# A ring of 64 row tiles, 24 of them in the node rows, and earlier register loads, in four graph attention layers

### What does this kernel compute?

```python
def _gat_layer(x, src, dst, W, a_s, a_d, b, num_nodes):   # 4 heads of 64
    h = (x @ W).reshape(num_nodes, H, F)
    al_s = jnp.einsum('nhf,hf->nh', h, a_s)
    al_d = jnp.einsum('nhf,hf->nh', h, a_d)
    e = jax.nn.leaky_relu(al_s[src] + al_d[dst], 0.2)
    emax = jax.ops.segment_max(e, dst, num_segments=num_nodes)
    ee = jnp.exp(e - emax[dst])
    denom = jax.ops.segment_sum(ee, dst, num_segments=num_nodes)
    alpha = ee / (denom[dst] + 1e-16)
    out = jax.ops.segment_sum(alpha[:, :, None] * h[src], dst, num_segments=num_nodes)
    return out.reshape(num_nodes, H * F) + b
```

### What does the change do?

One-pass layers fetch row tiles into a ring of 64: slots 0 to 39 are the old ones, slots 40 to 63 lie in the node rows `m.he`. The semaphores for landed groups are still ten, and the one-hot matrices keep their ring of 40; so a fetch of group g waits for the products of group g-16 and for the score of the chunk that holds group g-10. VectorE's register loads for a chunk's first 12 tiles move to before its wait for the totals, and the first two pairs are added after the third group is weighed.

```diff
--- before.py
+++ after.py
@@ -49,6 +49,8 @@
 RING = J * K
 KF = 4
 JF = RING // KF
+DEEP = 64
+JD = DEEP // KF
 CH = 24
 RF = (CH + 1) * H1
 KINDS = 7
@@ -1795,6 +1797,13 @@
     return row.rearrange("p (h c) -> p h c", h=H1)
 
 
+def ring_rows(m, t, n):
+
+    at = t % DEEP
+    assert at + n <= (RING if at < RING else DEEP)
+    return m.rows[:, at:at + n, :] if at < RING else m.he[:, at - RING:at - RING + n, :]
+
+
 def first_nodes(m, engine, tile, n):
 
     _, first = m.nc.values_load_multi_w_load_instructions(
@@ -1834,10 +1843,12 @@
     f = m.fz
     m.n.sync.wait(pool, tables)
     for g in range(NG):
+        if g >= JD:
+            pool.wait_ge(f.on_product, NQ * layer + 2 * (g - JD) + 2)
         if g >= JF:
-            pool.wait_ge(f.on_product, NQ * layer + 2 * (g - JF) + 2)
+            pool.wait_ge(f.on_scored, NC * layer + (g - JF) * KF // CH + 1)
         for t in range(g * KF, g * KF + KF):
-            pool.indirect_dma_start(out=m.rows[:, t % RING, :], out_offset=None, in_=m.row_table[:, :],
+            pool.indirect_dma_start(out=ring_rows(m, t, 1)[:, 0, :], out_offset=None, in_=m.row_table[:, :],
                                     in_offset=bass.IndirectOffsetOnAxis(ap=m.src_i[:, t:t + 1], axis=0)
                                     ).then_inc(f.landed[g % JF], 16)
 
@@ -1941,10 +1952,11 @@
         if q >= 4:
             pe.wait_ge(f.on_added, T * layer + 2 * (q - 4) + 2)
         for i in range(2):
-            at = (2 * q + i) % RING
+            t = 2 * q + i
+            row = ring_rows(m, t, 1)[:, 0, :]
             for half in range(2):
                 last = pe.matmul(f.products[q % 4][:, (2 * i + half) * P:(2 * i + half + 1) * P],
-                                 m.rows[:, at, half * P:(half + 1) * P], m.sel[:, at, :], start=True, stop=True)
+                                 row[:, half * P:(half + 1) * P], m.sel[:, t % RING, :], start=True, stop=True)
         last.then_inc(f.on_product, 1)
 
     def ends_to_rows(ends, there, c):
@@ -2007,9 +2019,10 @@
         dve.wait_ge(f.on_ald, NG * layer + (t + n) // KF)
         begin = t
         while begin < t + n:
-            at = begin % RING
-            end = min(t + n, begin + RING - at)
-            step.mark(dve.tensor_tensor(f.scores[:, begin - t:end - t, :], m.rows[:, at:at + end - begin, D:ROWS],
+            at = begin % DEEP
+            end = min(t + n, begin + (RING if at < RING else DEEP) - at)
+            step.mark(dve.tensor_tensor(f.scores[:, begin - t:end - t, :],
+                                        ring_rows(m, begin, end - begin)[:, :, D:ROWS],
                                         f.reached[:, begin - t:end - t, :], ALU.add))
             begin = end
         step.wait()
@@ -2019,8 +2032,8 @@
 
     def weigh(c, g):
 
-        at, t = g % JF * KF, g * KF - CHUNKS[c][0]
-        rows = m.rows[:, at:at + KF, 0:D].rearrange("p k (h d) -> p k h d", h=H1)
+        t = g * KF - CHUNKS[c][0]
+        rows = ring_rows(m, g * KF, KF)[:, :, 0:D].rearrange("p k (h d) -> p k h d", h=H1)
         edges = f.attention[:, c % 2, :, t:t + KF].rearrange("p h k -> p k h")
         dve.tensor_tensor(rows, rows, edges.unsqueeze(3).to_broadcast([P, KF, H1, D // H1]), ALU.mult
                           ).then_inc(f.on_weighed, 1)
@@ -2109,11 +2122,14 @@
         dve.scalar_tensor_tensor(f.total, leads1, f.sum_cols[:, 0:1], f.second, ALU.mult, ALU.add).then_inc(f.on_asked, 1)
         if old:
             add(pairs[11], first)
+        t, n = CHUNKS[c]
+        first = nodes(t, t + min(n, CH // 2))
 
         dve.wait_ge(f.on_answered, answered(layer, c, TOTALS_IN))
         step(dve.tensor_scalar(f.inverse, f.total_back, least, None, guard))
         step(dve.reciprocal(f.inverse, f.inverse))
         step(dve.tensor_tensor(f.attention[:, b].rearrange("p h t -> p (h t)"), f.grown_back, f.inverse, ALU.mult))
+        return first
 
     step.mark(dve.memset(f.flags, 0.0))
     step.mark(dve.memset(f.cells, -BIG))
@@ -2126,9 +2142,8 @@
     late = {}
     for c, (t, n) in enumerate(CHUNKS):
         score(c)
-        soften(c, c > 0, late)
+        first = soften(c, c > 0, late)
         half = min(n, CH // 2)
-        first = nodes(t, t + half)
         if c:
             dve.wait_ge(f.on_added, T * layer + t)
             at = m.acc[:, :, bass.ds(first[t], 1)]
@@ -2136,12 +2151,15 @@
         groups, pairs = list(groups_of(c)), list(pairs_of(c))
         for i in range(min(4, len(groups))):
             weigh(c, groups[i])
-            if i:
-                for q in pairs[2 * i - 2:2 * i]:
+            if i == 2:
+                for q in pairs[0:2]:
+                    add(q, first)
+            elif i == 3:
+                for q in pairs[2:6]:
                     add(q, first)
         if n > half:
             late = nodes(t + half, t + n)
-    for q in pairs[-2:]:
+    for q in pairs:
         add(q, first)
     dve.wait_ge(f.on_added, T * (layer + 1))
```

### Where does the old version spend its time?

How to read it: one execution, slowest core, us unless ns; L and a number is a source line. 1 busy time by engine, 2 the same in 40 slices (tenths; PEclk the granted TensorE clock), 3 DMA queues, 4 the chain that set the end, 5 groups by cost and what they waited for, 6 DMA issues and landing times.

```text
span 6016.1 us, 81294 instructions
## 1 busy us (share of the span) xinstructions
PE 3609.7 (60%) x20528; PEld 3272.7 (54%) x20528; DVE 3587.4 (60%) x8191; ACT 2312.9 (38%) x5490; POOL 3134.0 (52%) x3142
## 2 busy tenths in 40 slices
PE   5888825555145557724666626566665666657666
PEld 3888824444145545514666625566654666546665
DVE  3865516666874443246666655566664666646666
ACT  3011104333143324434555403455544555445554
POOL 0277747777557770005666300666626666256662
PEclk9555557787577778866777658677776777767777
DMA  3233237666113330025555220555525554255553
GB/s 103 73 95 88 78 27 226 196 196 188 50 59 92 93 93 30 5 43 130 121 127 123 63 41 11 138 123 119 121 59 138 121 121 120 61 134 125 122 123 79
DMA packets 716749, 609.73 MB, mean 101 GB/s; under 512 B 471000, under 2 KB 611659, under 8 KB 715568
## 3 DMA queue, kind: packets, MB, share of 16 engines
q0 software_dynamic: 140800, 357.94, 22.0%
q1 hardware_dynamic: 575649, 248.42, 17.5%
HBM read 563.62 MB, written 42.34 MB: 101 GB/s over the span
## 4 chain that ended last, share of the span: by engine, by line
POOL 28%; PE 20%; issue 16%; DVE 14%; ACT 13%; DMA 6%; DVEq 1%; SPq 1%; ACTq 0%; POOLq 0%; PEldq 0%
POOL sb_rows L520 14%; POOL sorted_edges L485 7%; ACT sb_sel L1887 7%; PE bank_low L1946 7%; POOL sb_rows L1840 7%; DMA sb_rows<-row_table,sb_src_i 3%; ACT sb_sel L1890 3%; DVE sb_sums L2037 2%; PE bank_low L1240 2%; PE bank_high L1931 2%; PE bank_high L1511 1%; DVE sb_sums L873 1%; PE bank_low L1522 1%; PE bank_low L1025 1%; PE bank_high L1946 1%
## 5 line engine op out<-in xcount | busy, mean ns | idle before, releaser
L1840 POOL DMA_INDIRECT sb_rows<-row_table,sb_src_i x1760 | 1664.6, 946 | 1996.2 <-DMA dst_table<-sb_w 1047.2
L1946 PE MATMUL bank_low<-sb_sel,sb_rows 128*128 128x128 f32 x5280 | 976.1, 356 | 352.9 <-issue 338.1
L1946 PEld LDWEIGHTS bank_low<-sb_sel,sb_rows 128*128 128x128 f32 x5280 | 904.1, 264 | 361.6 <-issue 361.4
L2037 DVE TENSOR_TENSOR sb_sums<-sb_sums,bank_low 128x256 f32 x1320 | 554.0, 420 | 275.0 <-PE bank_low L1946 168.2
L520 POOL DMA_INDIRECT sb_rows<-v_table,sb_src_i x440 | 512.7, 1165 | 235.2 <-issue 129.8
L1931 PE MATMUL bank_high<-sb_sums 128*128 128x4 f32 x3520 | 465.1, 261 | 247.0 <-DMA sb_sums<-dst_table 192.3
L1931 PEld LDWEIGHTS bank_high<-sb_sums 128*128 128x128 f32 x3520 | 475.3, 214 | 250.0 <-issue 232.3
L520 POOL DMA_INDIRECT sb_rows<-k_table,sb_src_i x440 | 491.8, 1118 | 194.2 <-issue 134.0
L1887 ACT ACTIVATE sb_sel<-sb_w 128x128 f32<-128x128 f32 x1760 | 555.0, 385 | 0.0
L2025 DVE TENSOR_TENSOR sb_rows<-sb_rows,bank_low 128x1024 f32<-128x1024 f32 x440 | 527.0, 1212 | 6.5 <-DVE bank_low L2116 3.8
L1898 ACT ACTIVATE sb_sums<-sb_sums,sb_cols 128x512 f32<-128x512 bf16 x440 | 314.6, 715 | 527.2 <-PE bank_high L1931 276.2
(11 more groups left out here) (384 smaller groups left out, 7116.7 us busy)
## 6 DMA issues: line engine op xcount, KB each, us to landing
sb_sums<-q_table SPq DMA_DIRECT2D x440, 128.0 KB
sb_sums<-loc_rows SPq DMA_DIRECT2D x440, 128.0 KB
sb_rows<-in_dst_row SPq DMA_DIRECT2D x55, 512.0 KB, 3.8
sb_rows<-row_table,sb_src_i POOLq DMA_INDIRECT x1760
sb_sums<-dst_table SPq DMA_DIRECT2D x1760, 2.0 KB
sb_edge<-run_flags SPq DMA_DIRECT2D x288, 84.0 KB
sb_rows<-in_efT SPq DMA_DIRECT2D x55, 260.0 KB
row_table<-sb_h SPq DMA_DIRECT2D x4, 2843.8 KB
```

Source lines behind the costliest of these rows:

```text
L1840: pool.indirect_dma_start(out=m.rows[:, t % RING, :], out_offset=None, in_=m.row_table[:, :], in_offset=bass.IndirectOffsetOnAxis(ap=m.src ...
L1946: last = pe.matmul(f.products[q % 4][:, (2 * i + half) * P:(2 * i + half + 1) * P], m.rows[:, at, half * P:(half + 1) * P], m.sel[:, at, : ...
L2037: dve.tensor_tensor(w, w, bank, ALU.add).then_inc(f.on_added, 1)
```

### How fast was the old version?

| | |
|---|---|
| median of three runs | 6020.49 us |
| the profiled execution's own time | 6017.91 us |
| its span | 6016.1 us |
| busy: TensorE, VectorE, GpSimd, ScalarE | 60%, 60%, 52%, 38% |
| granted TensorE clock, mean | 0.703 of full speed |
| row gathers of the four layers (L1840), 1760 | 1664.6 us, 946 ns each |
| products (L1946), VectorE's adds of them (L2037) | 976.1 and 252.2 us by bank, 554.0 us |

### What was expected?

The prediction took TensorE's last look-ups to bound scoring once row fetches no longer did. Gains of 66 us from the ring and 45 us from register loads, 111 us rounded up slightly, gave 5905 us, range 5840 to 5965.

### What happened to the run time?

Faster: a run takes 2.4% less time than it did.

The changed kernel takes 5873.99 us (median of four, 5870.57 to 5880.23) against 6020.74 us before: a ratio of 0.9759, 95% interval 0.9742 to 0.9776, so 146.8 us less. The forecast was 5905 us. One execution of the kernel with the register loads and the order of the adds on the ring of 40 took 10614.66 us; it was in a slow state, and that kernel's time is the median of its other three.

What follows compares the result with a forecast made beforehand.

Steps and rivals of the forecast that it cites:

- The bound that was named: Before scoring: TensorE's last destination look-ups, ending at 4731.65 plus 2.76 us, would replace row fetches, leaving 3.5 us of wait.
- The ring's term: Scoring's wait for rows with 64 buffers: 47 waits fall from 4.9 to 3.5 us, gaining 66 us.
- The forecast's 37 us for each layer's first chunk: Scoring's wait for rows at each layer's start: estimated 37 us apiece, taken out of 378 us over 51 waits.
- one chunk's residue of 3.5 us: Wait before scoring that look-ups would still impose, read from the one chunk shown and applied to 47 waits.
- The register loads' term: Head of VectorE's weighing: 1.03 us of loads moved into the wait for totals, 0.6 us a chunk, 45 us.
- The order of the adds: VectorE's weighing: adding after the third weigh fills waits for products, but TensorE runs without a gap, so nothing counted.
- The slower side: DMA engines: fetches crowd small window loads, each look-up chain 2 us longer, 152 us, about 6060 us; chance of slower 0.07.

### Why was the prediction right, and where its terms missed?

The kernel became 146.8 us faster, from 6020.7 to 5874.0 us; 5905 us was forecast, within a range that held the result. Below, the chunk interval is the time from one chunk's scoring to the next within a layer (72 of them, 35.88 us on average before and 33.86 us after), and TensorE's stretch is its unbroken run of products and look-ups in each interval. In the kernels before and after every stretch begins at half clock (granted clock 0.50) after a pause, and one over 15.5 us is called long.

**Main cause.** With 40 buffers a chunk's last row tiles could be fetched only once the chunk before it had its first products, and 47 of 72 scorings inside the layers were released by a row fetch. With 64 buffers none are, and the idle time that rows ended fell from 378.0 us (51 waits) to 134.5 us (4, each layer's first chunk). The deeper ring alone, without the rest of the change, measured 5877.4 us: 142 of the 147 us. With only half the rows fetched by the changed kernel the chunk interval stayed at 33.94 us against 33.86, so rows no longer pace it.

**The bound that was named is the bound.** The forecast said that TensorE's look-ups would take over and keep about 3.5 us of the wait. They did: the look-ups ended 64 waits of 266.3 us in all, 4.2 us each, and scoring follows the last look-up by 0.34 us on average (1.50 before).

**The ring's term, 66 us forecast, 142 us measured alone.** This is the step that was most mis-sized. It allowed for 47 chunks, each with 4.9 us of wait falling to 3.5. Measured, the time between last look-up and score fell by 1.12 us over 72 intervals, 81 us. The forecast's 37 us for each layer's first chunk was too much for the first layer (23.9 us), so the other 47 waits were 5.2 us each, and one chunk's residue of 3.5 us stood for all. The rest was not thought of. TensorE's stretch became 0.54 us shorter, 39 us in all, as 7 of 72 instead of 23 were long, and the softmax 0.23 us shorter, 17 us. The forecast took TensorE's stretch as of fixed length. The stretch became shorter because less of it ran at half clock, 4.28 us on average instead of 5.44; why the deeper ring does that, and what shortened the softmax, isn't shown.

**The register loads' term, 45 us forecast, 2 us measured beside the ring.** The forecast put the loads into a wait for the totals and counted 0.6 us a chunk. The local arithmetic nearly held: the first product comes 0.89 us sooner and the softmax grows by 0.43 us, which leaves 0.46 us. But with the loads moved TensorE had 17 long stretches instead of 7, and its mean stretch grew by 0.38 us. The granted clock accounts for it: the mean time at half clock in a stretch grew from 4.28 to 5.14 us, and half of that is lost. With 14 unused products filling TensorE's pause every stretch began at full clock, and the mean stretch was 12.57 us without the loads moved and 12.58 us with them.

On the old ring the loads and the new order gave 43 us. There the longer stretch (15.38 us instead of 14.86) cost nothing, as the rows' wait behind it became shorter by nearly as much: from first product to next scoring it was 16.36 us before and 16.42 us with them. With 64 buffers no such wait is left to take it. The two gains fall 38 us short of adding up, and 72 x 0.38 = 27 us of that are the clock's. What the loads would give at a steady clock stays open, since the unused products held the first product up in 57 of 72 chunks with the loads moved and in 56 without.

**The order of the adds, counted as nothing.** Right: with the old order back and the rest kept the kernel took 5875.2 us against 5874.0. VectorE's waits ahead of the adds fell by 52 us between before and after, and none of it was on the path, as TensorE ran without a gap there.

**The slower side**, small window loads crowded out by fetches that run ahead, didn't come: the look-ups follow on without a gap, and halving the fetches left the chunk interval as it was.

So the direction and the bound were foreseen, but that the sum came out near is in part luck, by two errors that partly cancel: 76 us too little for the ring, 43 us too much for the register loads. Why the ring alone has so few long stretches isn't settled: the kernels differ in the length of TensorE's pauses and in when they come, and no kernel varied one of these alone.

The Trainium skill, page "TensorE: Matmul & The Clock Gate", section "HAM oscillation — how this bites in real kernels", describes a kernel whose waits between bursts of matmuls put the clock back to half, so that each burst begins slow. The trace agrees: after a pause of 3.51 us the products at 4607.00 us began at a granted clock of 0.50.

### What carries over to other kernels?

When a wait is taken away, find what would have ended it a moment later and average that over all turns of the loop, not over the one in the timeline; then look at what else that bound depends on: here the look-ups stood at the end of a stretch of TensorE whose length moved with the clock (14.3 to 15.4 us on average in the kernels without fillers). A wait behind such a stretch hides its variation, and once the wait is gone it counts: 142 and 43 us alone, 147 together. Idle time that vanishes from an engine is no gain unless the engine that follows was waiting for it. Where TensorE pauses a few us in every turn, treat its stretch as two lengths with a frequency, and read both from the granted clock before and after a change.

### What did the runs show of the hardware that wasn't expected?

- Eight 128x128 f32 products (16 instructions in the trace) took 3.75 us from a granted clock of 0.50 (1.2 GHz) and 2.02 to 2.03 us at 1.00 (2.4 GHz). The half clock lasted past 3.5 us of unbroken work in each of the three stretches looked at, and past 7.4 us in the long one, though the pauses ahead of it and of the usual one of the same kernel were equal (3.52 and 3.51 us).
- In four versions of this kernel without fillers, which differ in buffers and in VectorE's order alone, 7, 17, 23 and 34 of 72 stretches were long, and the mean stretch went from 14.32 to 15.38 us with them.
- Filler matmuls ahead of the stretch shortened it (14.32 to 12.57 us), yet gave only 35 us by the ratios (0.9765 to 0.9707) of the 126 us that this makes over 72 chunks, for where the clock was down the fillers took 5.67 us instead of 3.39 us in the chunk shown and held the first product up.
- With the ring of 64 GpSimd's fetches took the same 946 ns on average as with 40, and fetching half as many left the chunk interval at 33.94 us against 33.86, so their running ahead cost the other queues nothing that the interval shows.
